# An FP4 feed-forward phase as a three-round pipeline, with the first steps of the next attention phase issued inside it

## The edit

The FP4 phase is unrolled and goes through `pipeline` with an order list for each engine; a sequence is spread over three rounds (lags 0, 1 and 2), so that 8 sequences take 10 rounds. The gate and up halves of the tiles use six banks (0, 2 and 4, each with the one after it), some shared with other steps. The layer norm's subtraction and scaling move from VectorE to GpSimd. The rounding constant is added by a second ScalarE pass, the first rounding pass on VectorE becomes a plain addition and the second one, for the hidden layer, a subtraction on GpSimd. `attention_front` allocates the attention's first tiles and issues, ahead of rounds 5 to 9 of the FP4 phase, the fill of one operand tile, the first sequence's layer norm, projection and split, the offset row, and at the end of SyncE's work the first three stacks. The attention phase starts at round 1 with new order lists and banks; the fills of the two `QS` tiles are dropped, `KS[1]` is filled by VectorE, and the last three stacks of each sequence move to lag 1. The diff, cut:

```diff
-def pipeline(order, steps, count):
-
-
-
-    for n in range(count + max(lag for lag, *step in order)):
+def pipeline(order, steps, count, first=0, ahead=None):
+
+
+
+    for n in range(first, count + max(lag for lag, *step in order)):
+        if ahead:
+            ahead(n)
         for lag, name, *k in order:
             if 0 <= n - lag < count:
...
-B_AHEAD = ("stats", "normalise", "quotient", "x_exponent", "x_round", "turn_in", "first_gate")
-B_ORDER = [("stats",), ("gate", 2), ("normalise",), ("quotient",), ("gate", 3), ("x_exponent",), ("exponent", 0),
-           ("exponent", 1), ("x_round",), ("exponent", 2), ("exponent", 3), ("round", 0), ("round", 1),
-           ("turn_in",), ("turn_h", 0), ("round", 2), ("round", 3), ("first_gate", 0), ("turn_h", 1),
-           ("first_gate", 1), ("down", 0), ("turn_h", 2), ("down", 1), ("turn_h", 3), ("down", 2), ("down", 3),
-           ("add",)]
-
-
-def b_turns(eng, steps):
-    take(B_ORDER, B_AHEAD, steps, None, (0,))
-    with eng.Fori(0, B - 1) as i:
-        take(B_ORDER, B_AHEAD, steps, (i,), (i + 1,))
-    take(B_ORDER, B_AHEAD, steps, (B - 1,), None)
+B_TENSOR_ORDER = [(1, "gate", 0), (2, "turn_h", 3), (2, "turn_h", 2), (2, "turn_h", 1), (2, "turn_h", 0),
+                  (2, "down"), (0, "turn_in"), (0, "gate", 2), (0, "gate", 3), (0, "gate", 1)]
+B_VECTOR_ORDER = [(0, "stats"), (2, "summed", 3), (2, "exponent", 0), (2, "summed", 2), (1, "silu", 2),
+                  (1, "silu", 3), (1, "hidden", 2), (1, "hidden", 3), (1, "maxima", 2), (1, "silu", 1),
+                  (0, "x_maxima"), (1, "hidden", 1), (0, "x_reciprocal"), (1, "maxima", 3), (1, "maxima", 1),
+                  (1, "silu", 0), (2, "summed", 0), (0, "x_exponent"), (1, "hidden", 0), (1, "reciprocal", 1),
+                  (1, "reciprocal", 2), (1, "reciprocal", 3), (0, "x_rounded"), (1, "exponent", 1),
+                  (1, "maxima", 0), (1, "exponent", 3), (1, "exponent", 2), (1, "reciprocal", 0), (1, "summed", 1),
+                  (2, "add")]
+B_SCALAR_ORDER = [(2, "step", 0), (1, "gate", 1), (1, "gate", 0), (0, "x_step"), (2, "turn_h", 3),
+                  (2, "turn_h", 1), (2, "turn_h", 2), (2, "turn_h", 0), (1, "step", 1), (0, "turn_in"),
+                  (1, "step", 3), (1, "step", 2), (0, "gate", 2), (0, "gate", 3)]
+B_POOL_ORDER = [(0, "deviation"), (0, "normalise"), (2, "rounded", 3), (2, "rounded", 2), (2, "scaled", 2),
+                (0, "x_scales"), (0, "x_quotient"), (2, "scaled", 3), (2, "rounded", 0), (1, "scales", 2),
+                (2, "scaled", 0), (1, "quotient", 1), (1, "quotient", 2), (1, "quotient", 3), (1, "scales", 3),
+                (0, "x_scaled"), (1, "quotient", 0), (1, "rounded", 1), (1, "scales", 1), (1, "scales", 0),
+                (1, "scaled", 1)]
+B_BANK = {("gate", 0): 2, ("turn_h", 3): 3, ("turn_h", 2): 4, ("turn_h", 1): 0, ("turn_h", 0): 3, ("down",): 5,
+        ("turn_in",): 1, ("gate", 2): 4, ("gate", 3): 2, ("gate", 1): 0}
 
...
+    g["b_out"], ahead = x_out, g["front"]
...
-            def normalise(i):
-                v.wait_ge(ln.ready.sem, ln.ready.at(i))
-                v.wait_ge(x_n.sem, x_n.prior(i))
                 for t in range(TL):
-                    v.tensor_scalar(V[:, t * P:(t + 1) * P], tile2(X, i * TL + t), ln.mean(t), ln.scale(t),
...
-                v.scalar_tensor_tensor(XW[:, 3, :], XW[:, 2, :], MAGIC, XW[:, 0, :], ALU.add,
-                                       ALU.add).then_inc(x_round.sem, 1)
-                v.wait_ge(x_round.sem, x_round.at(i, 0))
-                v.wait_ge(x_q.sem, x_q.prior(i))
-                v.scalar_tensor_tensor(XW[:, 4, :], XW[:, 2, :], MAGIC, XW[:, 3, :], ALU.add, ALU.subtract,
-                                       reverse1=True).then_inc(x_round.sem, 1)
-
-            def gate(i, t):
-                gb, ub = banks[:, 2 * (t % 2), 0:FF0], banks[:, 2 * (t % 2) + 1, 0:FF0]
-                v.wait_ge(g_th.sem, g_th.at(i, t))
...
+            def silu(i, t):
+                v.wait_ge(g_th[t].sem, g_th[t].at(i))
+                v.scalar_tensor_tensor(GU[:, t, :], TH[:, t, :], 1.0, banks[:, B_BANK["gate", t], 0:FF0], ALU.add,
+                                       ALU.mult).then_inc(g_silu[t].sem, 1)
+
+            def hidden(i, t):
+                v.wait_ge(g_silu[t].sem, g_silu[t].at(i))
+                v.scalar_tensor_tensor(HH[:, t, :], GU[:, t, :], 0.5, banks[:, B_BANK["gate", t] + 1, 0:FF0], ALU.mult,
+                                       ALU.mult).then_inc(h_ready[t].sem, 1)
...
-            def rounded(i, t):
-                v.wait_ge(h_r.sem, h_r.at(i, t))
-                v.scalar_tensor_tensor(HW[:, t, 3, :], HW[:, t, 2, :], MAGIC, HW[:, t, 0, :], ALU.add,
-                                       ALU.add).then_inc(h_round.sem, 1)
-                v.wait_ge(h_round.sem, h_round.at(i, 2 * t))
-                v.scalar_tensor_tensor(HW[:, t, 3, :], HW[:, t, 2, :], MAGIC, HW[:, t, 3, :], ALU.add,
-                                       ALU.subtract, reverse1=True).then_inc(h_round.sem, 1)
...
+            def summed(i, t):
...
+                v.tensor_tensor(HW[:, t, 4, :], HW[:, t, 3, :], HW[:, t, 0, :], ALU.add).then_inc(h_sum[t].sem, 1)
...
+            pipeline(B_VECTOR_ORDER, dict(stats=stats, x_maxima=x_maxima, x_reciprocal=x_reciprocal,
+                                          x_exponent=x_exponent, x_rounded=x_rounded, silu=silu, hidden=hidden,
+                                          maxima=maxima, reciprocal=reciprocal, exponent=exponent, summed=summed,
+                                          add=add), B, ahead=ahead["vector"])
...
+            def normalise(i):
+                p.wait_ge(rr_ready.sem, rr_ready.at(i))
+                p.tensor_tensor(V[:], sequence(i), bc(AG[:, :, 0], D), ALU.subtract).then_inc(centred.sem, 1)
+                p.wait_ge(centred.sem, centred.at(i))
+                p.wait_ge(rr_ready.sem, rr_ready.at(i))
+                p.tensor_tensor(V[:], V[:], bc(RR[:, 1, :], D), ALU.mult).then_inc(v_ready.sem, 1)
...
+            def rounded(i, t):
+                p.wait_ge(h_sum[t].sem, h_sum[t].at(i))
+                p.tensor_tensor(HW[:, t, 4, :], HW[:, t, 4, :], HW[:, t, 3, :], ALU.subtract).then_inc(h_round[t].sem, 1)
...
+                a.activation(HW[:, t, 3, :], HW[:, t, 2, :], ACT.Identity, bias=BIG[:, 0:1]).then_inc(h_big[t].sem, 1)
...
+
+        @block.sync
+        def _(sp):
+            ahead["sync"]()
...
+    def split_high(i):
+        p.wait_ge(qk_ready.sem, qk_ready.at(i, 0))
+        if i >= 1:
+            p.wait_ge(stacked[3].sem, stacked[3].at(i - 1))
+        p.tensor_copy(PART[:, 0, :, :], QK[:]).then_inc(high_copy.sem, 1)
+        p.wait_ge(high_copy.sem, high_copy.at(i))
+        p.tensor_tensor(REST[:], QK[:], PART[:, 0, :, :], ALU.subtract).then_inc(high_ready.sem, 1)
+
+    def split_low(i):
+        p.wait_ge(high_ready.sem, high_ready.at(i))
+        if i >= 1 and i <= 3:
+            p.wait_ge(stacked[4].sem, stacked[4].at(i - 1))
+            p.wait_ge(stacked[5].sem, stacked[5].at(i - 1))
+        p.tensor_copy(PART[:, 1, :, :], REST[:]).then_inc(low_copy.sem, 1)
+        p.wait_ge(low_copy.sem, low_copy.at(i))
+        p.tensor_tensor(PART[:, 2, :, :], REST[:], PART[:, 1, :, :], ALU.subtract).then_inc(low_ready.sem, 1)
...
+    def vector(n):
+        if n == 5:
+            v.tensor_scalar(VEC[:, 0:1], VEC[:, 0:1], HD1 ** -0.5, None, ALU.mult).then_inc(filled, 1)
+            v.tensor_scalar(BV[:], ones, VEC[:, 2:3], None, ALU.mult).then_inc(filled, 1)
+            v.memset(KS[0][:], 0.0).then_inc(filled, 1)
+        elif n == 6:
+            v.wait_ge(g["b_out"].sem, g["b_out"].at(0))
+            stats(0)
+        elif n == 8:
+            v.wait_ge(set_c, 1)
+            v.tensor_copy(CB[:], banks[:, 6, 0:D]).then_inc(filled, 1)
+
+    def gpsimd(n):
+        if n == 7:
+            deviation(0)
+            normalise(0)
+        elif n == 9:
+            split_high(0)
+            split_low(0)
+
+    def scalar(n):
+        if n == 8:
+            a.wait_ge(filled, 1)
+            turned(0)
+            take_qk(0, 1)
+            take_qk(0, 0)
+
+    def tensor(n):
+        if n == 7:
+            pe.wait_ge(filled, 2)
+            pe.matmul(banks[:, 6, 0:D], BV[:], WP[:], start=True, stop=False)
+            pe.matmul(banks[:, 6, 0:D], ones[0:1, :], ROW[0:1, D:2 * D], start=False, stop=True).then_inc(set_c, 1)
+        elif n == 8:
+            turn_x(0)
+            pe.wait_ge(filled, 4)
+            project(0, 1)
+            project(0, 0)
+
+    def sync():
+        sp.wait_ge(filled, 3)
+        ones_rows(0)
+        sp.wait_ge(set_d, 64)
+        for k in (0, 1, 2):
+            stack(0, k)
...
         @block.vector
         def _(v):
-            v.tensor_scalar(VEC[:, 0:1], VEC[:, 0:1], HD1 ** -0.5, None, ALU.mult).then_inc(set_v, 1)
-            v.tensor_scalar(BV[:], ones, VEC[:, 2:3], None, ALU.mult).then_inc(set_v, 1)
             v.memset(VA[0][:], 1.0).then_inc(set_v, 1)
```

(156 more changed lines are left out.)

837 lines of the change are left out of this document (399 added, 438 removed).

## The program it belongs to

```python
def fp4_quant_dequant(x):                       # blocks of 16 along the last dim
    scale = max(max(abs(xb), -1) / 6, 1e-12)
    idx = searchsorted(_MID, abs(xb / scale))
    return _GRID[idx] * sign(xb / scale) * scale

h = layernorm(x)
g, u = fp4_linear(h, w_gate), fp4_linear(h, w_up)       # 352 columns each
x = x + fp4_linear(silu(g) * u, w_down)                 # fp4_linear quantises both operands
h = layernorm(x)
q, k, v = split(h @ W.w_attn.T + W.b_attn)              # 16 heads of 8
x = x + softmax(causal(q @ k.T / sqrt(8))) @ v @ W.w_proj.T + W.b_proj
```

## Where the time went without the edit

| what | us |
|---|---|
| median of the timed runs | 1655.5 |
| the profiled execution: its own time / its span | 1657.47 / 1655.8 |
| first to last addition of the FP4 phase's result, 8 sequences | 365.7 to 528.9 |
| first to last addition of the attention's result, 8 sequences | 667.9 to 908.1 |
| TensorE busy over the span | 1327.3 (80%) |
| VectorE / GpSimd / ScalarE busy | 1174.3 / 1056.7 / 884.5 |

### One profiled run, no edit

One profiled execution on the slowest core, in us unless ns is written; L12 is line 12 of the kernel. 1 busy time (PEld: TensorE's weight loads), 2 busy tenths in 40 slices (PEclk: granted clock), 3 DMA queues, 4 the chain that ended last, 5 costly groups with the idle time before them and its releaser, 6 DMA issues. The chain is left out here.

```text
span 1655.8 us, 38165 instructions
## 1 busy us (share of the span) xinstructions
PE 1327.3 (80%) x15421; PEld 916.2 (55%) x15421; DVE 1174.3 (71%) x2766; ACT 884.5 (53%) x1543; POOL 1056.7 (64%) x1069
## 2 busy tenths in 40 slices
PE   2688878445454279999997589999999999999986
PEld 1465656333233145666663266676666666666664
DVE  2888888678887177888883357777777777777753
ACT  2566656123223026776765255666666666666652
POOL 3888887144445426766744777777777777777750
PEclk9799989776777579999999699999999999999998
DMA  3000000000000011111100200000000000000000
GB/s 109 1 1 1 1 1 1 0 0 0 0 0 1 30 49 41 43 46 46 44 24 2 84 5 6 5 5 5 5 5 6 6 5 5 12 12 11 12 11 24
DMA packets 34647, 27.40 MB, mean 17 GB/s; under 512 B 14961, under 2 KB 32562, under 8 KB 34482
## 3 DMA queue, kind: packets, MB, share of 16 engines
q1 hardware_dynamic: 34482, 25.07, 4.9%
HBM read 8.02 MB, written 2.10 MB: 6 GB/s over the span
## 5 line engine op out<-in xcount | busy, mean ns | idle before, releaser
L2108 POOL TENSOR_TENSOR d_ss<-d_ss,mhalf 128x16 f32<-128x16 f32 x64 | 187.7, 2932 | 5.3
L1357 ACT ACTIVATE c_pt<-banks 128x512 f32<-128x512 f32 x256 | 142.9, 600 | 25.0 <-PE banks L1651 22.8
L2113 POOL TENSOR_TENSOR d_qa<-d_qa,d_qb 128x1024 f32<-128x1024 f32 x64 | 150.6, 2362 | 0.0
L1554 PE MATMUL banks<-c_ks,c_qs 96*128 96x256 bf16 (+3 forms) x512 | 123.5, 313 | 28.6 <-DMA c_qs<-c_part 18.5
L2300 PE MATMUL banks<-d_wq,d_ht 128*128 128x512 f32 x256 | 128.0, 625 | 16.7 <-DVE d_qb L1989 9.9
L431 POOL TENSOR_TENSOR a_yh<-a_yh,a_tp 128x511 f32<-128x511 f32 (+2 forms) x96 | 116.6, 1221 | 21.4 <-ACT a_tp L483 16.3
L1491 POOL TENSOR_SCALAR_AFFINE_SELECT c_pt<-c_pt 128x384 f32<-128x384 f32 x128 | 67.2, 525 | 98.4 <-ACT c_pt L1357 98.4
L2119 POOL TENSOR_TENSOR d_qn<-d_qa,d_ss 128x1024 f32<-128x1024 f32 x64 | 121.8, 1903 | 2.3
L2185 ACT ACTIVATE d_sq<-banks 128x1024 f32<-128x1024 f32 x64 | 65.6, 1025 | 102.4 <-PE banks L2300 102.4
L2000 DVE TENSOR_REDUCE d_ss<-d_sq 128x16 f32<-128x1024 f32 x64 | 77.6, 1214 | 47.2 <-ACT d_sq L2185 47.2
L1651 PE MATMUL banks<-c_qs,c_ks 128*128 128x384 bf16 (+3 forms) x512 | 100.8, 301 | 4.7 <-ACT c_pt L1357 1.7
(11 more groups left out here) (294 smaller groups left out, 4256.6 us busy)
## 6 DMA issues: line engine op xcount, KB each, us to landing
c_qs<-c_part SPq DMA_DIRECT2D x96, 64.0 KB
c_ks<-c_part SPq DMA_DIRECT2D x192, 32.0 KB
out<-x SPq DMA_DIRECT2D x8, 256.0 KB, 2.6
d_hs<-y SPq DMA_DIRECT2D x64, 31.8 KB
d_w<-in_d_w SPq DMA_DIRECT2D x2, 857.0 KB, 10.2
d_wq<-in_d_wq SPq DMA_DIRECT2D x2, 832.0 KB, 6.2
c_qs<-c_mhl SPq DMA_DIRECT2D x64, 4.0 KB
d_hs<-y SPq DMA_DIRECT2D x48, 0.2 KB
```

Source lines behind the costliest of these rows:

```text
L1357: last = a.activation(PT[:, slot, block_at:block_at + 512], banks[:, at, :], ACT.Exp)
L1554: pe.matmul(to, q[:, t * P:(t + 1) * P], key[:, 2 * pair + j, 0:(t + 1) * P], start=True, stop=False)
L2108: p.tensor_tensor(SS[:, 2, t, :], SS[:, 1, t, :], g["mhalf"][:, 0:2 * H2], ALU.pow)\
L2113: p.tensor_tensor(QA[:, t % 2, :], QA[:, t % 2, :], QB[:, t % 2, :], ALU.add)\
```

## On the chip

The edit saved 1.7% of the run time.

The changed kernel takes 1630.7 us, the median of four runs from 1626.39 to 1631.36, against 1657.27 us (1652.66 to 1659.8) before: a ratio of 0.9829, 95% interval 0.9806 to 0.9851, or about 28 us less by the ratio (the two medians lie 26.6 us apart). Forecast were 1608 us and a range of 1592 to 1628: the direction is right, the gain is about 0.6 of the forecast one, and the time lies 2.7 us above the range.

What follows compares the result with a forecast made beforehand. VectorE was taken to pace the old FP4 phase, GpSimd the new one, and TensorE the attention's steady part; 1655.5 less 17 (FP4 phase) less 31 (attention's head) gave 1607.5, predicted as 1608 us, range 1592 to 1628.

Steps and rivals of the forecast that it cites:

- The wait behind the FP4 phase: Between FP4 phase and first score matmul: about 31 of 44.4 us go; barrier, table load, one fill stay, some 5.
- late stacks: Attention's start: the high heads' stacks start after the ones row, so their scores come about 8 us later.
- I keep 17 of these 23 us: FP4 phase: ten rounds take 183 us against 206; of that 23 us gain, 17 are counted.
- 183 us for the phase: FP4 phase: rounds of 12 and 17, six at 19.5, drain 18 and 16, plus 3 for attention's layer norm.
- 3 for the layer norm: FP4 phase: 3 us added to the ten rounds for the attention's layer norm.
- under the drain: End of FP4 phase: the attention's fills, layer norm, projection, split and first stacks go under the FP4 drain.
- the 6 us held back from the 23: FP4 phase: only 17 of 23 us counted, as GpSimd and VectorE seemed to hold each other up.
- GpSimd becomes the pacer: FP4 rounds: GpSimd's work rises to 17.1 us a sequence, 19 to 20 with gaps and waits; VectorE falls to 16.4.
- New orders give nothing there: Attention's steady part: TensorE is busy for 160 of 160 us at full clock, so new orders gain nothing.

## Looking back

### Why the prediction was right about the direction and wrong about the size

The main cause of the measured gain is the three-round FP4 pipeline. Alone, with the old attention behind it, it brings the kernel to 0.9865 of the time before (22 us of 28), and its phase from 206.2 to 186.1 us. The attention's first steps (its head) run inside that phase bring 13 us more, measured against the changed kernel with the head put behind the FP4 phase again (0.9907), and the other edits to the attention cost 7. The head's place takes 40 us of waiting away against that kernel (41.2 to 1.5 us) and pays back 28: 17 in the FP4 phase, 8 between the first score and the first addition, and 3 later, of which 2.2 are a lower clock in the profiled execution (below). Rounds are counted from 0 here: sequences enter in rounds 0 to 7, and the last two rounds are the drain.

**The wait behind the FP4 phase: right in size, by two misses that cancel.** The forecast took 31 of 44.4 us away: some 5 would stay and 8 be given back by late stacks. From the end of the FP4 phase to the attention's first addition the two profiles show 138.4 and 106.2 us, so 32.2: 43.0 at the first score matmul, where 1.5 us stayed instead of 5, less 10.8 behind it instead of 8. The form of the debt differs. In the timeline view of the changed kernel, the second sequence's statistics stand behind a fill on VectorE, GpSimd's normalising behind them, and TensorE stands for 7.1 us; then for 5.2 us for the high heads' stacks:

```profile
526.05 3.47 DVE L1389 MEMSET c_ks<- 128x4096 uint32 x1 [0.80 <-issue]
...
529.44 0.81 DVE L1221 BATCH_NORM_STATS2 c_bn<-x 128x6 f32<-128x128 f32 x4
...
530.75 0.23 POOL L1237 TENSOR_SCALAR c_rr<-c_ag 128x4 f32<-128x4 f32 x1 [5.96 <-DVE c_ag L1224]
...
533.30 1.04 POOL L1246 TENSOR_TENSOR c_v<-c_v,c_rr 128x512 f32<-128x512 f32 x1
...
534.39 1.12 PE L1270 MATMUL banks<-consts_sb,c_v 128*128 128x128 f32 x4 [7.15 <-POOL c_v L1246]
...
547.69 0.39 PE L1669 MATMUL banks<-c_ks,c_qs 96*128 96x256 bf16 x1 [5.25 <-DMA c_ks<-c_part]
```

**"I keep 17 of these 23 us" in the FP4 phase: the step that failed.** The sum had 183 us for the phase with the head in it; measured were 205.7, so a gain of 0.4 us where 17 were kept. Without the head the phase takes 186.1 us with the old attention and 189.0 with the new one, so the pipeline itself was sized about right: three rounds of fill 52.5 to 54.2 us where 48.5 were booked, 20.5 a round where 19.5 were, and 31 us of drain where 34 were. What was mis-sized is the rent that the head pays for its place. Against the same rounds of the kernel with the head behind the phase, it costs 3.4 us in round 5 (a fill), 3.6 in round 7 (the layer norm, with GpSimd busy for 21.8 us instead of 18.4), 2.3 in round 8 (the projection) and 7.6 in round 9 (the split), together 16.9. I had booked 3 for the layer norm, which is near; the fill, the projection and the split had no term in the sum, as they were to go under the drain, and the 6 us held back from the 23 were for VectorE and GpSimd holding each other up. Round 5 is one fill on VectorE, ahead of the round's statistics (timeline view, VectorE, changed kernel):

```profile
411.15 0.69 DVE L871 TENSOR_TENSOR x<-banks,x 128x512 f32<-128x512 f32 x1 [1.32 <-PE banks L1039]
411.75 0.14 DVE L1285 TENSOR_SCALAR c_vec_sb<-c_vec_sb 128x1 f32<-128x1 f32 x1
411.81 0.28 DVE L1286 TENSOR_SCALAR c_bv<-consts_sb,c_vec_sb 128x128 f32<-128x128 f32 x1
412.89 3.47 DVE L1287 MEMSET c_ks<- 128x4096 uint32 x1 [0.80 <-issue]
416.28 0.81 DVE L792 BATCH_NORM_STATS2 b_bn<-x 128x6 f32<-128x128 f32 x4
```

The last round is the dear one. The drain looks empty by busy time (with the pipeline alone GpSimd is busy for 5.6 of the last round's 13.8 us), but what is left in it is one chain, and the split's four passes stand at the front of GpSimd's list, ahead of the rounding that this chain waits for. The timeline view of the changed kernel:

```profile
502.51 1.33 POOL L1252 CAST c_part<-c_qk 128x1024 bf16<-128x1024 f32 x1
503.92 2.12 POOL L1254 TENSOR_TENSOR c_rest<-c_qk,c_part 128x1024 f32<-128x1024 f32 x1
506.11 1.04 POOL L1261 CAST c_part<-c_rest 128x1024 bf16<-128x1024 f32 x1
...
507.22 2.12 POOL L1263 TENSOR_TENSOR c_part<-c_rest,c_part 128x1024 bf16<-128x1024 f32 x1
...
509.30 1.81 POOL L924 TENSOR_TENSOR b_hw<-b_hw 128x352 f32<-128x352 f32 x2
...
512.77 2.82 PE L1031 MATMUL banks<-consts_sb,b_hw 128*128 128x128 f32 x12 [13.08 <-POOL b_hw L933]
...
520.97 0.69 DVE L871 TENSOR_TENSOR x<-banks,x 128x512 f32<-128x512 f32 x1 [18.02 <-PE banks L1039]
```

TensorE stands for 13.1 us and VectorE for 18.0, and 6.8 us of it are the split, from 502.5 to 509.3. The split's place was in the diff: it is issued before round 9's own steps.

**"GpSimd becomes the pacer", 19 to 20 us a round: near in size, wrong in cause.** An undisturbed round takes 20.5 us, with GpSimd busy for 18.3 and VectorE for 18.4. With GpSimd's rounding subtraction left out for all but 16 of 352 columns, 2.2 to 2.9 us less work for it, a round took 20.0 to 20.1; with VectorE's rounding addition cut in the same way, 1.4 us less work for it, 20.5; with the last product cut from 24 matmuls to 8, 20.7 to 20.8; with the subtraction and the product both cut, 19.7 to 19.9. GpSimd isn't the limit by itself, nor is VectorE. TensorE's part isn't settled: with the product cut its granted clock was 0.66 to 0.67 in these rounds instead of 0.75, and its other matmuls took two thirds of the saving back. Which chain through the five lists is the limit stays open. GpSimd's load did count elsewhere: relieved, the whole phase took 198.4 us instead of 205.7, with 3.1 us of that in round 7, where it has the head's layer norm on top.

**"New orders give nothing there": wrong, by 8.6 us in the two profiles.** The steady rounds are indeed the same, 37.7 to 37.8 us from addition to addition in both kernels. The last rounds are not: the last two took 33.2 and 19.3 us before, 35.6 and 24.2 with the change, and 33.4 and 23.5 with the head put behind the FP4 phase. The 35.6 us are this one execution's: TensorE's mean granted clock was 0.90 in that round, and 1.00 with the head behind the FP4 phase, where the same work took 2.2 us less (windows view, the changed kernel first):

```profile
816.84:852.39 35.55, 32.58 (x292) 17.79 (x290) 18.69 (x43) 23.66 (x45) 14.34 (x35) 0.90 0.01 2
```

```profile
836.53:869.90 33.37, 30.07 (x292) 16.99 (x290) 18.69 (x43) 23.61 (x45) 14.31 (x35) 1.00 0.01 2
```

Most of what the new attention code costs lies in the very last round: 22.6 to 25.6 us in the profiles of all six kernels that have it, 19.3 and 20.0 in those of the two with the old one. From first to last addition that code costs 4.5 us (245.4 against 240.9); 2.2 us are the clock, and the other 1.9 of the 8.6 are no more than what these stretches differ by among the kernels with the same attention code. The waits view of the last two rounds shows TensorE waiting for GpSimd's masking of the exponentials ahead of the value products, with the change (and by the same 4.1 us with the head behind the FP4 phase)

```profile
PE banks L1879 <- POOL c_pt L1633: 4.1, 2, 2.2
```

and with the old attention code

```profile
PE banks L1824 <- POOL c_pt L1551: 0.8, 2, 0.5
```

Whether the order lists or the other edits of the attention make that difference wasn't parted.

Sum by the two profiles: 0.4 us in the FP4 phase and 32.2 behind it, less 8.6 later and 0.3 at the end, is 23.7; the other 7.5 of the 31.2 us lie ahead of the phase's first statistics. Of them 6.2 are in the state-space phase, which the change doesn't touch, and 1.3 in the start of the FP4 phase, a gain of the change that the forecast didn't have: every kernel with the unrolled phase shows it.

### What to carry to other kernels

Work that is moved under a phase is free only if it doesn't stand in front of that phase's chain: price it round by round, on the engine and at the place in the list where it is issued, and above all in the drain, where busy time is low because everything waits for one chain. When a change joins two ideas, part them before judging either: here one alone gave 22 of 28 us. And an engine that is busy for 90% of a round isn't shown to be its limit; take some of its work away and measure, and read TensorE's granted clock before and after the cut, since it can fall with the work that was taken away (here from 0.75 to 0.67).

### What the runs showed of the hardware

VectorE and GpSimd stretch each other's passes when both are nearly full. In the timeline view of the changed kernel the same addition of 128x512, both operands in SBUF, takes 0.69 us in the first round, where GpSimd stands idle, and 1.02 us beside it; a pass with one operand in PSUM keeps its 0.51 us (0.505 to 0.520 in all 32 passes of its line):

```profile
325.35 0.69 DVE L815 TENSOR_TENSOR b_xw<-b_xw 128x512 f32<-128x512 f32 x1 [1.54 <-ACT b_xw L959]
```

```profile
360.45 0.51 DVE L826 SCALAR_TENSOR_TENSOR b_h<-b_gu,banks 128x352 f32<-128x352 f32 x1
...
362.52 3.16 POOL L919 TENSOR_TENSOR b_hw<-b_h,b_hs 128x352 f32<-128x352 f32 x3
...
362.84 1.02 DVE L815 TENSOR_TENSOR b_xw<-b_xw 128x512 f32<-128x512 f32 x1
```

The Trainium skill, "SBUF — State Buffer", section "Who interferes with whom", says that a VectorE instruction with two SBUF inputs contends with a GpSimd instruction that reads SBUF, that the port pair they share is an exclusive lock, and that a VectorE instruction with at most one SBUF input, outside the two-port modes, doesn't contend. The trace agrees: 0.69 to 1.02 us for the one, 0.51 us for the other. That one waits until the other is done shows best beside a long pass. In the kernel with GpSimd's subtraction cut, an addition of 128x352 on VectorE, whose shortest of 32 passes takes 0.46 us, takes 1.51 us: it starts inside a GpSimd pass that ends at 504.53 us, and ends 0.38 us behind it. The longest takes 2.46 us and ends 0.38 us behind the GpSimd pass beside it as well, at 508.39 and 508.01 us. Timeline view of that kernel:

```profile
502.41 2.12 POOL L1255 TENSOR_TENSOR c_rest<-c_qk,c_part 128x1024 f32<-128x1024 f32 x1
...
503.40 1.51 DVE L867 TENSOR_TENSOR b_hw<-b_hw 128x352 f32<-128x352 f32 x1
```

So work moved from VectorE to GpSimd can lengthen what stays on either: with GpSimd's subtraction cut to 16 columns VectorE's untouched list was busy for 17.0 us a round instead of 18.4, and GpSimd's quotient pass went from 796 ns before to 1045 ns in two rounds of the changed kernel (its scaling pass didn't grow: 876 and 856 ns).

In the rows of the profile a fill goes by the number of elements written, on either engine: the same 128x8192 of bf16 took VectorE 3.47 us, written as 4096 words of 32 bits, and GpSimd 6.92 us in the kernel before, written as 8192 of 16 bits, and 128x2048 of f32 took 1.76 us on VectorE and 1.80 on GpSimd.

```profile
535.79 6.92 POOL L1433 MEMSET c_ks<- 128x8192 bf16 x1
```

In the kernels before and after VectorE also stood for 0.80 us ahead of each of its fills of 4096 words, with nothing in the profile that it waited for, so that such a fill held it for 4.3 us. In the kernel before, GpSimd's 6.92 us stood ahead of its first normalising; in the changed one a fill on VectorE stands ahead of the second sequence's statistics.
